# Performer and top-32 attention in pairs of heads on strips of the array, with a written order of steps

## What was changed

The Performer multiplies only the 32 rows of a head (a strip), without a masked copy of the query features, and issues two heads together. The heads of layer 3 go in pairs of neighbouring strips. ScalarE copies their scores to SBUF, and VectorE's rounds run there. The scores are then made a second time with keys on the partitions; a bf16 matmul adds the negative maximum of each query, and four bf16 matmuls with the identity add a penalty of -1e30 to every score that is not among the 32. One exponential gives the turned probabilities. The order of steps is written out as a string of P and Q for each block. Cut to its core:

```diff
 class Performer(Units):
-        self.units(4, H, 1, 3, 3)
+        self.units(3, H // 2, 1, 1, 3)
...
-            out, kf, q1 = b[u % 2], self.kf[:, u // HG, :], self.q1[:, u % self.RING, :]
-            nc.tensor.matmul(out[:, 0:T], kf[:, 0:P], q1, start=True, stop=True)
-            nc.tensor.matmul(out[:, T:T + P], kf[:, P:T], q1[:, P:T], start=True, stop=True).then_inc(self.a_ps, 1)
+            for h in (u, u + 1):
+                r = self.strip(h)
+                nc.tensor.matmul(b[h % 3][:, 0:T], self.kf[r, h // HG, 0:P], self.qf[r, h // HG, :], start=True, stop=True)
+            for h in (u, u + 1):
+                r = self.strip(h)
+                nc.tensor.matmul(b[h % 3][:, T:T + P], self.kf[r, h // HG, P:T], self.qf[r, h // HG, P:T], start=True,
+                                 stop=True).then_inc(self.a_ps, 1)
...
+            for h in (u, u + 1):
+                nc.tensor.matmul(b[3][self.strip(h), half:half + T], self.v[:, 0, h, :], self.a[h % 4][:, 0:T],
+                                 start=True, stop=False)
+            for h in (u, u + 1):
+                mm = nc.tensor.matmul(b[3][self.strip(h), half + P:half + T], self.v[:, 1, h, :], self.a[h % 4][:, T:T + P],
+                                      start=False, stop=True)
+            mm.then_inc(self.pv_done, 1)
...
+class TopStripHeads(Units):
...
+        self.R = topk // 8
+        self.units(3, H // 2, 2 * self.R, 5, 6)
...
+    def pe_scores(self, pe, u):
...
+        for j in range(NT):
+            for v in (u, u + 1):
+                r = self.strip(v)
+                mm = self.k.nc.tensor.matmul(self.banks[v % 2][:, j * T:(j + 1) * T], self.q1[r, v // NG, j * P:(j + 1) * P],
+                                             self.kT[r, :], start=True, stop=True)
...
+    def pe_turned_scores(self, pe, u):
...
+        for kt in range(NT):
+            for v in (u, u + 1):
+                r = self.strip(v)
+                nc.tensor.matmul(self.banks[v % 2][:, kt * T:(kt + 1) * T], self.kT[r, kt * P:(kt + 1) * P], self.q1[r, v // NG, :],
+                                 start=(kt == 0), stop=False)
+        for v in (u, u + 1):
+            r = self.strip(v)
+            nc.tensor.matmul(self.banks[v % 2][:, :].rearrange("p (k t) -> p k t", k=NT),
+                             self.k.max_rows16[r, 0:1].broadcast_to([PAD, P]),
+                             self.mT[r, :].unsqueeze(1).broadcast_to([PAD, NT, T]), start=False, stop=False)
+        for v in (u, u + 1):
+            pe.wait_ge(self.pen_ready, v + 1)
+            for kt in range(NT):
+                for j in range(NT):
+                    mm = nc.tensor.matmul(self.banks[v % 2][:, kt * T + j * P:kt * T + (j + 1) * P],
+                                          self.pen[:, v % 2, j, kt * P:(kt + 1) * P], self.k.ident16[:, :], start=False,
+                                          stop=(kt == NT - 1 and j == NT - 1))
+            mm.then_inc(self.st_done, 1)
...
+    def pe_pv(self, pe, u):
...
+        for kt in range(NT):
+            for v in (u, u + 1):
+                mm = self.k.nc.tensor.matmul(self.banks[3][self.strip(v), (a % 2) * T:(a % 2 + 1) * T], self.v[:, kt, self.head(v), :],
+                                             self.pT[v % 2][:, kt, :], start=(kt == 0), stop=(kt == NT - 1))
...
+    def pool_penalty(self, pool, u):
...
+        self.k.nc.gpsimd.tensor_scalar(self.pen[:, u % 2, :, :], self.work[u % 4], 0.5 * (SENT + GONE), -1.0e30, ALU.is_gt,
+                                       ALU.mult).then_inc(self.pen_ready, 1)
...
-def interleaved(chunks, pace):
+def interleaved(chunks, order):
...
+    lanes = {letter: iter(lane) for letter, lane in zip("QP", lanes)}
+    return [next(lanes[letter]) for letter in order]
```

More of the change, by code:

```diff
@@ L293 @@
 class Performer(Units):
-    RING = 4
     def __init__(self, k, side, x, ctxT, ctx_tok, banks, load, before):
@@ L304, in __init__ @@
         self.ksq = work.pT[:, 0, 0, :]
-        self.qf, self.kf, self.q1 = work.qT, work.kT, work.extra
+        self.qf, self.kf = work.qT, work.kT
         self.v = work.v
@@ L352, in pe @@
         if u >= 0:
-            g, a = divmod(u, HG)
-            pe.wait_ge(self.a_masked, u + 1)
+            g = u // HG
+            pe.wait_ge(self.a_masked, u + 2)
             if u == 0:
                 pe.wait_ge(self.v_ready, 1)
-            if a == 0 and g > 0:
+            if u % HG == 0 and g > 0:
                 pe.wait_ge(self.oT_copied, g)
-            out = b[2][PAD * a:PAD * (a + 1), (g % 2) * T:(g % 2 + 1) * T]
-            nc.tensor.matmul(out, self.v[:, 0, u, :], self.a[u % 4][:, 0:T], start=True, stop=False)
@@ L685, in dve @@
                                         AX.X, ALU.max, negate=True).then_inc(self.max_ready, 1)
+        c = self.close(s)
+        if c == 2:
+            self.dve_normalise(dve)
+        if c == 5:
+            dve.wait_ge(self.out_ps, 1)
+            self.chain.link(dve, nc.vector.scalar_tensor_tensor(
+                out=self.x[:, :, :], in0=self.banks[3][:, 0:NT * D].rearrange("p (j d) -> p j d", j=NT),
+                scalar=self.k.tg[:, self.gate:self.gate + 1], in1=self.x[:, :, :], op0=ALU.mult, op1=ALU.add))
@@ new lines, with __init__, top_count, first_max @@
+class TopStripHeads(Units):
+    def __init__(self, k, side, layer, x, ctxT, banks, tag, topk, gate):
+        self.name = f"heads{layer}"
+        self.k, self.x, self.banks, self.layer, self.gate = k, x, banks, layer, gate
+        self.order = "kvq"
+        self.ln = LayerNorm(k, side, tag, x, banks[0])
+        self.kvT = ctxT
+        buf = Workspace(k, side)
+        self.kT, self.qT, self.q1 = buf.kT[:, 0, :], buf.kT[:, 1, :], buf.qT
+        self.v, self.oT = buf.v, buf.oT
+        self.work = [t[:, u, :, :] for t in (buf.work, buf.p) for u in range(2)]
+        self.pT = [buf.pT[:, u, :, :] for u in range(2)]
+        self.pen = k.sb("top_pen", [P, 2, NT, T], BF16)
+        self.lead, self.eight = k.sb("top_lead", [P, 2, NT, 8]), k.sb("top_eight", [P, NT, 8])
+        self.nmax, self.left = k.sb("top_nmax", [P, 2, NT]), k.sb("top_left", [P, 2, NT])
+        self.parts, self.mT = k.sb("top_parts", [P, NT, P], BF16), k.sb("top_mT", [P, T], BF16)
+        self.rden, self.o = k.sb(f"att_rden{side}", [P, NT, H]), self.ln.y
+        self.otT = self.ln.yT
+        n = f"att{side}_"
+        self.chain = Chain(k.sem(n + "dve"))
+        self.proj, self.proj_copied, self.q1_ready = k.sem(n + "proj"), k.sem(n + "proj_copied"), k.sem(n + "q1")
+        self.scores, self.s_copied, self.top = k.sem(n + "scores"), k.sem(n + "s_copied"), k.sem(n + "top")
+        self.pen_ready, self.parts_ready = k.sem(n + "pen"), k.sem(n + "parts")
+        self.m_turned, self.mT_ready = k.sem(n + "m_turned"), k.sem(n + "mT")
+        self.st_done, self.exp_done = k.sem(n + "st"), k.sem(n + "exp")
+        self.pv_done, self.oT_copied, self.back = k.sem(n + "pv"), k.sem(n + "oT"), k.sem(n + "back")
+        self.o_ready, self.o_turned, self.otT_ready = k.sem(n + "o"), k.sem(n + "o_turned"), k.sem(n + "otT")
+        self.out_ps = k.sem(n + "out")
+        self.R = topk // 8
+        self.units(3, H // 2, 2 * self.R, 5, 6)
+        self.topn = 0
+    def top_count(self, u, r):
+        return 2 * NT * (u * self.R + r + 1)
+    def first_max(self, u):
+        return self.top_count(u, 0) - NT
+    def strip(self, u):
+        return slice(PAD * (u % NG), PAD * (u % NG + 1))
+    def head(self, u):
+        return HG * (u % NG) + u // NG
+    def projected(self, s):
+        early = self.order[0:2] if self.order == "kvq" else ""
+        return early if s == 0 else self.order[len(early):] if s == 2 else ""
+    def project(self, pe, what):
+        nc, w, b, L = self.k.nc, self.k.w, self.banks, self.layer
+        if what == "k":
+            mm = nc.tensor.matmul(b[2][:, 0:T], w[f"wk{L}"], self.kvT[:, :], start=True, stop=True)
+        elif what == "q":
+            mm = nc.tensor.matmul(b[3][:, 0:T], w[f"wq{L}"], self.ln.yT[:, :], start=True, stop=True)
+        else:
+            for j in range(NT):
+                out = b[1][:, j * D:(j + 1) * D]
+                nc.tensor.matmul(out, self.kvT[:, j * P:(j + 1) * P], w[f"wv{L}"], start=True, stop=False)
+                mm = nc.tensor.matmul(out, self.k.one(f"bv{L}"), w[f"bv{L}"], start=False, stop=True)
+        mm.then_inc(self.proj, 1)
+    def pe_scores(self, pe, u):
+        if u == 0:
+            pe.wait_ge(self.proj_copied, 3)
+        else:
+            pe.wait_ge(self.s_copied, u)
+        if u >= 4:
+            pe.wait_ge(self.exp_done, u - 2)
+        pe.wait_ge(self.q1_ready, u // NG + 1)
+        for j in range(NT):
[3 more added lines that the diff above has]
+                                             self.kT[r, :], start=True, stop=True)
+                if j == NT - 1:
+                    mm.then_inc(self.scores, 1)
+    def pe_maxima(self, pe, p):
+        pe.wait_ge(self.parts_ready, 5 * (p + 1))
+        if p >= 1:
```

(205 more changed lines are left out.)

133 lines of the change are left out of this document (64 added, 69 removed).

## What the kernel has to compute

```python
# layer 0: Performer, 16 heads of width 8, 32 random features, causal
q_kernel = jnp.exp(h_q + (proj_q - q_stab))
k_kernel = jnp.exp(h_k + (proj_k - k_stab))
q_prime, k_prime = nc * (q_kernel + 1e-4), nc * (k_kernel + 1e-4)
...                                # per token: S += k' v^T, Z += k'; out = q' S / q' Z

# layer 3: 16 heads of width 8, the 32 largest scores of 256
scores = jnp.einsum('bhsd,bhnd->bhsn', Q, K) / SCALE
topk_scores, topk_indices = jax.lax.top_k(scores, 32)
sparse_weights = jax.nn.softmax(topk_scores, axis=-1)
context = jnp.einsum('bhsk,bhskd->bhsd', sparse_weights, sel_V)
return context @ Wo.T + bo
```

## Where the time went without the edit

| | us |
|---|---|
| device time, median of 3 (lowest, highest) | 2963.63 (2962.55, 2972.15) |
| span of the profiled execution | 2962.6 |
| TensorE matmul busy | 2528.0 |
| TensorE weight load busy (overlaps) | 1825.8 |
| VectorE busy | 2068.7 |
| ScalarE busy | 1397.4 |
| GpSimd busy | 910.4 |

### Its profile

The page is one execution under the profiler, slowest core; times in us unless marked ns, Lnnn a source line. Parts: engine busy times, 40 slices in busy tenths (PEclk is TensorE's granted clock), DMA queues, the critical chain, the costliest instruction groups (busy, mean ns, idle before and its releaser), DMA issues. The chain is left out here.

```text
span 2962.6 us, 41562 instructions
## 1 busy us (share of the span) xinstructions
PE 2528.0 (85%) x12585; PEld 1825.8 (62%) x12585; DVE 2068.7 (70%) x8036; ACT 1397.4 (47%) x3341; POOL 910.4 (31%) x1398
## 2 busy tenths in 40 slices
PE   5888888988888888898889879888898898879787
PEld 4555675666566557575657656656655666756555
DVE  1397878756687586866769578685766768778592
ACT  2334565644434445573343435556343345645541
POOL 3141213235234111323514211332442412132342
PEclk9889888989988988898998889888998988989798
DMA  5000000000000000000000000000000000000000
GB/s 210 6 1 1 1 1 1 1 6 3 1 6 2 2 1 1 1 1 6 3 6 3 1 2 1 1 1 6 3 1 6 3 1 1 1 1 1 1 1 4
DMA packets 9070, 22.15 MB, mean 7 GB/s; under 512 B 642, under 2 KB 7810, under 8 KB 8066
## 3 DMA queue, kind: packets, MB, share of 16 engines
q1 hardware_dynamic: 8834, 19.33, 1.7%
HBM read 18.28 MB, written 1.05 MB: 7 GB/s over the span
## 5 line engine op out<-in xcount | busy, mean ns | idle before, releaser
L198 DVE MATCH_REPLACE8 workQ<-top_eight,workQ 128x256 f32<-128x256 f32 x1664 | 666.3, 407 | 0.0
L200 DVE MAX8 top_eight<-workQ 128x8 f32<-128x256 f32 x1664 | 617.3, 412 | 0.8
L234 POOL TENSOR_TENSOR att_pQ<-att_pQ,top_rest 128x512 f32<-128x512 f32 x192 | 245.4, 1278 | 361.7 <-ACT top_rest L227 360.8
L507 PE MATMUL bank<-workP 128*128 128x256 f32 x1024 | 302.1, 423 | 14.1 <-POOL workP L646 4.9
L684 DVE TENSOR_REDUCE att_nmaxP<-bank 128x2 f32<-128x512 f32 x256 | 176.0, 687 | 181.4 <-PE bank L507 181.1
L567 PE MATMUL bank<-att_pTP,att_vP 128*32 128x256 f32 x1024 | 266.8, 385 | 0.6
L250 ACT ACTIVATE att_pTQ<-bank 128x512 f32<-128x512 f32 x192 | 115.4, 601 | 317.4 <-PE bank L119 317.3
L507 PEld LDWEIGHTS bank<-workP 128*128 128x128 f32 x1024 | 190.7, 205 | 102.3 <-issue 65.7
L217 ACT ACTIVATE att_pP<-bank,att_nmaxP 128x256 f32<-128x256 f32 x512 | 214.3, 476 | 37.2 <-DVE att_nmaxP L684 36.4
L646 POOL TENSOR_SCALAR workP<-workP,const 128x256 f32<-128x256 f32 x256 | 121.3, 478 | 349.6 <-PE bank L507 291.9
L250 ACT ACTIVATE att_pTP<-bank 128x512 f32<-128x512 f32 x256 | 153.5, 599 | 147.8 <-PE bank L119 146.8
(11 more groups left out here) (278 smaller groups left out, 4972.8 us busy)
## 6 DMA issues: line engine op xcount, KB each, us to landing
pack3w<-in_pack3w SPq DMA_DIRECT2D x1, 4608.0 KB, 21.2
pack4w<-in_pack4w SPq DMA_DIRECT2D x1, 4096.0 KB, 31.5
pack<-in_pack SPq DMA_DIRECT2D x1, 2266.0 KB, 10.8
pack<-in_pack SPq DMA_DIRECT2D x1, 1028.0 KB, 7.2
mix_wb<-in_ctx SPq DMA_DIRECT2D x1, 1024.0 KB, 4.8
x_in<-in_x SPq DMA_DIRECT2D x8, 128.0 KB, 2.2
ctx_tok<-in_ctx SPq DMA_DIRECT2D x8, 128.0 KB, 2.3
ctxT<-in_ctxT SPq DMA_DIRECT2D x8, 128.0 KB, 2.4
```

Of the source, the lines that this page charges most:

```text
L198: ins = nc.vector.match_replace(self.work[:, u % 2, j, :], eight, src, GONE)
L200: ins = nc.vector.max(eight, src)
L234: self.k.nc.gpsimd.tensor_tensor(v, v, self.rest[:, :, :], ALU.subtract).then_inc(self.p_ready, 1)
L507: mm = self.k.nc.tensor.matmul(self.banks[u % 2][:, j * T:(j + 1) * T], self.q1[:, u % self.RING, j * P:(j + 1) * P], self.kT, start=True, ...
```

## A guess before measuring

TensorE was taken to bound the kernel, busy for 2528.0 of 2962.6 us. Savings of 80 to 115 us in layer 3 and 90 to 115 in the Performer, about 195, less some 30 given back, gave 2800 us (2700 to 2940).

## Measured

Change in run time: -4.4%.

The changed kernel takes 2833.14 us (median of 4, 2829.55 to 2835.18) against 2963.89; the ratio is 0.9557 with a 95% interval of 0.9541 to 0.9572, so 4.4% faster.

What follows compares the result with a forecast made beforehand.

Steps and rivals of the forecast that it cites:

- the forecast's sum: Whole kernel: the sum goes by TensorE's work, about 195 us saved, with some 30 us given back.
- what must hide a longer chain: Layer-3 pairs: their dependent chain gets longer, and the written order must hide it while the shared time shrinks.
- TensorE's idle 435 us stay about as long, and 30 us are given back: Whole kernel: TensorE's 435 us of idling should last about as long; some 30 us of about 195 given back.
- Strips run side by side: Paired f32 matmuls on different 32-row or 32-column strips run at once, at 0.55 to 0.65 of their price; least sure step.
- The way named to slower: Strips don't overlap: layer 3 costs 100 us more, the Performer saves nothing, time 3060 us; slower given 0.14.
- Layer 3's saving of 80 to 115 us of TensorE work: Layer 3's 128 heads: each costs TensorE 2.3 to 2.6 us instead of 3.2, if strip pairs run at once.
- Its turning price of 1.06 us for four records: Layer 3 before the change: turning costs TensorE 1.06 us of a head's 3.2 us.
- The Performer's saving of 90 to 115 us: Performer scores and weighted sums: 258 us of TensorE work, of which pairing saves 90 to 115 us.
- VectorE and ScalarE: VectorE's selection stays as it is; ScalarE does one exponential of 512 columns a head instead of four of 256.
- GpSimd: GpSimd loses a masked copy of the query per head and has slack.

## Afterwards

### Why the prediction was right in its time and wrong in its reasons

The forecast was 2800 us (2700 to 2940), and 2833.1 us were measured. The main cause of the gain is not the one that carried the forecast's sum.

- **The main cause is the written order of steps together with the new layer-3 attention; the forecast's sum went by saved TensorE work.** It spoke of the order as what must hide a longer chain. Either one taken back takes back the gain. With both rewritten attentions in the old kernel's order, carried over step by step, the kernel took 2993.5 us, 1.009 of the kernel before; with the written order it takes 2833.1. With the written order and the old layer-3 attention it took 2957.8, 1.0009 of the kernel before. What the order does is seen in a block of layers 3 and 0: 218.1 us with TensorE idle for 36.1 us at a granted clock of 0.75 under the old order, against 189.9 us, 18.0 us idle and a clock of 0.81, for the same 947 TensorE records. In the blocks of layers 1 and 2, where nothing but the order changed, it brought 159.4 to 151.4 us.
- **"TensorE's idle 435 us stay about as long, and 30 us are given back" failed.** They fell to 365 us, and that is more than half of the gain. The order fills one lane's dependent chain with the other's work: in that block a 6.1 us wait for a normalised input is gone, one of 5.1 us in the mixed attention became 0.5, and one of 2.7 us in its softmax 0.9.
- **Strips run side by side: right.** Eight records of a pair of weighted sums took 1.06 us, as four of one head had. The way named to slower, strips that do not overlap, did not come about. But a way to slower was real: both attentions with the old order cost 30 us, and the kernel before with the new layer-3 attention alone took 2992.8 us, slower only where layer 0's chunk ran beside it (17.6 us in each of three blocks and 5.9 in the last two).
- **Layer 3's saving of 80 to 115 us of TensorE work was mis-sized, first of all by a slip.** The forecast put a head at 2.3 to 2.6 us in place of 3.2. Its own terms (3.25 us of f32 matmuls at 0.55 to 0.65 of their price, 0.44 for adding the maximum, 0.3 for the penalty) add up to 2.5 to 2.9, or 45 to 85 us saved. The groups went from 399.3 us (160.8 scores, 148.2 weighted sums, and 90.3 turning, which is the 137.0 before less the 46.7 that layer 1 keeps) to 359.9, or 39 us. A head now costs 2.81 us: 0.75 and 0.66 for the two sets of scores and 0.65 for the sums, which is 0.63 of the 3.25, 0.36 for the penalty, 0.22 for adding the maximum, and 0.15 for turning the maxima, which the forecast left out. Its turning price of 1.06 us for four records came from a stretch where the clock was low; at full level the same four take 0.60 to 0.66 us. The old price of a head hardly suffered from it (3.12 us by the groups against 3.2).
- **The Performer's saving of 90 to 115 us was too high and partly taken back.** At 2.4 GHz a pair step takes 1.63 us, where two steps of the old Performer took 3.2, but almost all of five of the eight Performer rows ran at 1.2 GHz, at 3.01 us a step. So its groups fell from 251.4 to 191.0 us, 60 us. With the old Performer put back, the kernel took 2852.7 us, so the strips are worth 20 us of time.
- **The clock was missing from the sum.** TensorE's mean granted clock over the span fell from 0.89 to 0.86. In the blocks of layers 3 and 0 it fell from 0.91 to 0.81, and TensorE was busy there as long as before; with the old Performer put back the clock was 0.89 there and the block as long (190.5 and 189.8 us). Both work savings, as the groups show them, add up to 100 us; the engine's busy time fell by 60.
- **VectorE and ScalarE: right. GpSimd: the wrong way.** VectorE's busy time stayed (2068.7 and 2066.5 us), ScalarE's fell by 126 us. GpSimd, which was to lose a masked copy per head, went from 910.4 to 950.1 us: the penalty of a head of layer 3 takes 1.93 us where the subtraction before it took 1.28, over 128 heads 83 us more, and the dropped copies saved less. It stayed the least busy engine.

That the time came out near the forecast is luck in part, for two mistakes nearly cancelled: the forecast took 195 us from TensorE's busy time, which fell by 60, and added 30 us to its idle time, which fell by 70.

What the runs leave undivided: beside layer 0, the order and the layer-3 attention work only together. With the written order and the old layer-3 attention such a block took 208.5 us, with the new attention and the old order 214.5, with neither 196.9 and with both 189.8; so neither has a share of its own there. An order written for the old stages was not run, so what re-merging alone would have given is not known, beyond the 8 us in each block of layers 1 and 2.

### What to carry to other kernels

Where two lanes share the engines through one merged list of steps, a rewritten stage can look bad only for its place in the list: merge again before judging it, since here the same rewrite cost 30 us under the old order and gained some 130 under a new one. Check each price of a TensorE group for the clock level under which it was read, and look for saved work at the granted clock of its own block, not in the sum of the groups. Pairs of small matmuls on different strips took hardly more time here than one of them, but long rows of them ran at half clock.

### What the runs showed of the hardware

The Performer's pair steps can run without a gap at the lower clock level for a whole row of steps. Two stretches of TensorE in the kernel after, beside layer 3 and beside layer 1:

```profile
1377.26 1.22 PE L333 MATMUL bank<-workP 32*128 32x256 f32 x4
1378.28 0.64 PE L336 MATMUL bank<-workP 32*128 32x128 f32 x4
1378.84 1.07 PE L348 MATMUL bank<-att_pTP,att_vP 128*32 128x256 f32 x4
1379.70 0.64 PE L351 MATMUL bank<-att_pTP,att_vP 128*32 128x128 f32 x4
1380.27 1.22 PE L333 MATMUL bank<-workP 32*128 32x256 f32 x4
```

```profile
1561.01 0.70 PE L333 MATMUL bank<-workP 32*128 32x256 f32 x4
1561.55 0.39 PE L336 MATMUL bank<-workP 32*128 32x128 f32 x4
1561.87 0.62 PE L348 MATMUL bank<-att_pP,att_vP 128*32 128x256 f32 x4
1562.32 0.39 PE L351 MATMUL bank<-att_pP,att_vP 128*32 128x128 f32 x4
1562.64 0.70 PE L333 MATMUL bank<-workP 32*128 32x256 f32 x4
```

The step takes 3.01 us in the first and 1.63 in the second. In the first TensorE is not idle between the steps and still stays at 1.2 GHz for the rest of the row. In the first block, which has no second lane, the old Performer needed 24.9 us for its 16 heads at 2.4 GHz, and the new one 24.7 us, all but its first pair at 1.2 GHz: the strips and the clock cancel.

A row of strips does not always fall: beside layer 1, in three of four blocks, the rows ran at 2.4 GHz throughout, and with the old layer-3 attention put back they did so in every block but the first. In the kernel after no row at the lower level climbed; a row of the old Performer did. With the old Performer put back, its row beside layer 3 begins at the lower level too, after a wait of 3.0 us, and is at full level 12 us later:

```profile
1356.95 1.19 PE L333 MATMUL bank<-workP 128*128 128x256 f32 x2 [3.04 <-POOL workP L385]
...
1369.08 0.70 PE L333 MATMUL bank<-workP 128*128 128x256 f32 x2
```

The row of pairs in the same block of the kernel after begins at 1360.85 us, after a wait of 3.9 us, and its last score matmuls at 1386.28 still take 1.22 us. The Trainium skill, page "TensorE: Matmul & The Clock Gate", part 1, says that the gate is set by how busy the engine has lately been; by that rule these gapless steps would come back to full level. They did not, so here the measurement decides. The rows show it for steps whose scores use 32 rows and whose sums use 32 columns; with two matmuls on the whole array added to each pair it stayed at 1.2 GHz too, at 4.46 us a step without a gap.

The same instructions can be given quite different clocks. Below is the first shared block of layers 1 and 0, in the kernel after and then in the same kernel with the old layer-3 attention put back, which does not occur in that block (stretch, us, busy us and instructions of TensorE, its weight loads, VectorE, ScalarE and GpSimd, granted clock, DMA share, GB/s):

```profile
131.30:277.80 146.50, 124.66 (x576) 82.50 (x577) 119.87 (x474) 62.15 (x149) 35.83 (x57) 0.78 0.01 4
```

```profile
130.20:263.60 133.40, 108.51 (x577) 73.92 (x577) 119.61 (x474) 61.76 (x149) 35.78 (x57) 0.90 0.01 4
```

TensorE's busy time differs by 16 us, about what the level explains (a clock 0.12 higher over 140 us, by estimate 17 us of full-level work), and the block by 13. A difference of that size in one block of two kernels can be the clock alone.
